# Last stage of a two-layer gated block: 128-row tiles, scaled forms by ScalarE, no clip, residual split between VectorE and GpSimd

## The edit

The stage is written out for 16 tiles of 128 rows in place of a loop over pairs of batches. ScalarE makes both scaled forms from `x` (`Identity` with a factor and an offset for each row), with three buffers for each. VectorE no longer scales and no longer clips; it finishes the right half of the output columns from PSUM (scale and residual in one operation). ScalarE scales the left half and GpSimd adds its residual. `y` has four buffers of one tile, each stored by its own DMA.

```diff
+    TILES, Y_SLOTS, AHEAD = B * TT, 4, 3
...
-        factor = sb("factor", [P, B, TT])
+        factor = sb("factor", [P, 2, B, TT])
+        offset = sb("offset", [P, 2, B, TT])
...
-        scaled = sb("scaled", [P, 2, TT, D])
-        shifted = sb("shifted", [P, TT, D])
-        magic = sb("magic", [P, TT, D])
-        total = sb("total", [P, TT, D])
-        xq = sb("xq", [P, 2, TT, D], BF16)
-        xqT = sb("xqT", [P, 2, KT, S], BF16)
-        y = sb("y", [P, 2, TT, D])
+        scaled = sb("scaled", [P, AHEAD, D])
+        shifted = sb("shifted", [P, AHEAD, D])
+        magic = sb("magic", [P, 2, D])
+        total = sb("total", [P, 2, D])
+        xq = sb("xq", [P, 2, D], BF16)
+        xqT = sb("xqT", [P, 2, D], BF16)
+        y = sb("y", [P, Y_SLOTS, D])
...
         def _(sp):
+            for k in range(TILES):
+                sp.wait_ge(left_ready, k + 1)
+                sp.wait_ge(right_ready, k + 1)
+                sp.dma_start(out[k // TT, k % TT * P:(k % TT + 1) * P, :], y[:, k % Y_SLOTS, :]
+                             ).then_inc(y_stored[k % Y_SLOTS], 16)
...
         def _(pool):
+            for k in range(TILES):
+                left = slice(0, HALF_N)
+                pool.wait_ge(left_scaled, k + 1)
+                nc.gpsimd.tensor_tensor(y[:, k % Y_SLOTS, left], y[:, k % Y_SLOTS, left], rows_of(k, left), ALU.add
+                                        ).then_inc(left_ready, 1)
...
         def _(pe):
+            def transposes(k):
+                pe.wait_ge(rounded, k + 1)
+                if k >= 2:
+                    pe.wait_ge(xqT_ready, k - 1)
+                for kt in range(KT):
+                    last = nc.tensor.transpose(psT[:, k % 2, kt * P:(kt + 1) * P], xq[:, k % 2, kt * P:(kt + 1) * P],
+                                               ident16[:, :])
+                last.then_inc(psT_full, 1)
+
+            def products(k, h):
+                if k >= 2:
+                    pe.wait_ge((left_scaled, right_ready)[h], k - 1)
+                for kt in range(KT):
+                    last = nc.tensor.matmul(psY[:, k % 2, h, :], xqT[:, k % 2, kt * P:(kt + 1) * P],
+                                            quant.weight[:, kt, h * HALF_N:(h + 1) * HALF_N],
+                                            start=(kt == 0), stop=(kt == KT - 1))
+                last.then_inc(psY_full, 1)
+
+            transposes(0)
+            for k in range(TILES):
+                pe.wait_ge(xqT_ready, k + 1)
+                products(k, 0)
+                if k + 1 < TILES:
+                    transposes(k + 1)
+                products(k, 1)
...
         def _(dve):
+            nc.vector.tensor_scalar(factor[:, 1], quant.rstd[:, :, :], quant.scale[:, 0:1], FP8_SHIFT, ALU.mult, ALU.mult
+                                    ).then_inc(factors_ready, 1)
+            dve.wait_ge(factors_ready, 2)
+            for m in range(2):
+                nc.vector.scalar_tensor_tensor(offset[:, m], quant.mean[:, :, :], -1.0, factor[:, m], op0=ALU.mult, op1=ALU.mult
+                                               ).then_inc(factors_ready, 1)
...
-            def round_and_clip(b, u):
-                dve.wait_ge(xqT_ready, 2 * b + 1)
-                for t in range(TT):
-                    dve.wait_ge(total_ready, TT * b + t + 1)
-                    fp8_minus_rounded(nc, xq[:, u, t, :], magic[:, t, :], total[:, t, :]).then_inc(rounded, 1)
-                dve.wait_ge(rounded, TT * b + TT)
-                fp8_clip(nc, xq[:, u, :, :].rearrange("p t d -> p (t d)")).then_inc(quantised, 1)
...
+            def exponent(k):
+                if k >= 2:
+                    dve.wait_ge(rounded, k - 1)
+                dve.wait_ge(shifted_ready, k + 1)
+                fp8_magic(nc, magic[:, k % 2, :], shifted[:, k % AHEAD, :]).then_inc(magic_ready, 1)
+
+            def add_exponent(k):
+                dve.wait_ge(magic_ready, k + 1)
+                fp8_add_magic(nc, total[:, k % 2, :], magic[:, k % 2, :], scaled[:, k % AHEAD, :]).then_inc(total_ready, 1)
+
+            def round_tile(k):
+                dve.wait_ge(total_ready, k + 1)
+                if k >= 2:
+                    dve.wait_ge(psT_full, k - 1)
+                fp8_minus_rounded(nc, xq[:, k % 2, :], magic[:, k % 2, :], total[:, k % 2, :]).then_inc(rounded, 1)
+
+            def finish_right(k):
+                right = slice(HALF_N, D)
+                dve.wait_ge(psY_full, 2 * k + 2)
+                if k >= Y_SLOTS:
+                    dve.wait_ge(y_stored[k % Y_SLOTS], 16 * (k // Y_SLOTS))
+                nc.vector.scalar_tensor_tensor(y[:, k % Y_SLOTS, right], psY[:, k % 2, 1, :], out_scale[:, 0:1], rows_of(k, right),
+                                               op0=ALU.mult, op1=ALU.add).then_inc(right_ready, 1)
+
+            exponent(0)
+            for k in range(TILES):
+                add_exponent(k)
+                if k + 1 < TILES:
+                    exponent(k + 1)
+                round_tile(k)
+                if k >= 2:
+                    finish_right(k - 2)
+            for k in range(TILES - 2, TILES):
+                finish_right(k)
...
         def _(act):
+            act.wait_ge(factors_ready, 4)
+
+            def scale(k):
+
+                b, t = k // TT, k % TT
+                if k >= AHEAD:
+                    act.wait_ge(total_ready, k - AHEAD + 1)
+                for m, dst in enumerate((scaled, shifted)):
+                    last = nc.scalar.activation(dst[:, k % AHEAD, :], rows_of(k), ACT.Identity, bias=offset[:, m, b, t:t + 1],
+                                                scale=factor[:, m, b, t:t + 1])
+                last.then_inc(shifted_ready, 1)
+
+            def copy_transposed(k):
+                act.wait_ge(psT_full, k + 1)
+                if k >= 2:
+                    act.wait_ge(psY_full, 2 * (k - 1))
+                nc.scalar.copy(xqT[:, k % 2, :], psT[:, k % 2, :]).then_inc(xqT_ready, 1)
+
+            def scale_left(k):
+                act.wait_ge(psY_full, 2 * k + 1)
+                if k >= Y_SLOTS:
+                    act.wait_ge(y_stored[k % Y_SLOTS], 16 * (k // Y_SLOTS))
+                nc.scalar.mul(y[:, k % Y_SLOTS, 0:HALF_N], psY[:, k % 2, 0, :], out_scale[:, 0:1]).then_inc(left_scaled, 1)
+
+            for k in range(AHEAD):
+                scale(k)
+            copy_transposed(0)
...
+            for k in range(TILES):
+                if k + AHEAD < TILES:
+                    scale(k + AHEAD)
+                if k + 1 < TILES:
+                    copy_transposed(k + 1)
+                scale_left(k)
```

More of the change, by code:

```diff
@@ L2227, in ffn1_stage @@
+        shifted = sb("shifted", [P, AHEAD, D])
[4 more added lines that the diff above has]
+        y = sb("y", [P, Y_SLOTS, D])
         psT = es.enter_context(nc.psum_tensor("q_psT", [P, 2, 2 * HALF_N], BF16))
-        psY = es.enter_context(nc.psum_tensor("q_psY", [P, 4, HALF_N], F32))
+        psY = es.enter_context(nc.psum_tensor("q_psY", [P, 2, 2, HALF_N], F32))
         ident_ready = sem("ident_ready")
@@ L2231, in ffn1_stage @@
         factors_ready, out_scale_ready = sem("factors_ready"), sem("out_scale_ready")
[L2232 to L2239, removed]
+        shifted_ready, magic_ready = sem("shifted_ready"), sem("magic_ready")
@@ L2241, in ffn1_stage, with rows_of @@
+        total_ready, rounded = sem("total_ready"), sem("rounded")
+        psT_full, xqT_ready, psY_full = sem("psT_full"), sem("xqT_ready"), sem("psY_full")
+        left_scaled, left_ready, right_ready = sem("left_scaled"), sem("left_ready"), sem("right_ready")
+        y_stored = [sem(f"y_stored{m}") for m in range(Y_SLOTS)]
         block = es.enter_context(nc.Block())
+        def rows_of(k, cols=slice(0, D)):
+            return x[:, k // TT, k % TT, cols]
         @block.sync
         def _(sp):
-            for u in range(2):
-                sp.sem_inc(y_stored[u], 1)
@@ L2255, in _ @@
+            for m in range(Y_SLOTS):
+                sp.wait_ge(y_stored[m], 16 * (TILES // Y_SLOTS))
         @block.gpsimd
@@ L2260, in _ @@
             nc.gpsimd.tensor_copy(ident16[:, :], sh.ident[:, :]).then_inc(ident_ready, 1)
-            with pool.Fori(0, PAIRS) as i:
-                for u in range(2):
-                    b = 2 * i + u
-                    for t in range(TT):
[L2265 to L2270, removed]
+            for k in range(TILES):
[3 more added lines that the diff above has]
+                                        ).then_inc(left_ready, 1)
         @block.tensor
@@ L2274, in _ @@
             pe.wait_ge(ident_ready, 1)
[L2276 to L2303, removed]
@@ L2305, in _ @@
-            with pe.Fori(0, PAIRS - 1) as i:
-                body(i, False)
-            body(PAIRS - 1, True)
+            def transposes(k):
[6 more added lines that the diff above has]
+                last.then_inc(psT_full, 1)
@@ L2314, in _ @@
             quant.scale_of(nc, dve, 0, 2).then_inc(quant.steps, 1)
```

(27 more changed lines are left out.)

## The program it belongs to

```python
def _L1_ffn_ref(x, weight):            # weight [1024, 1024]
    x2 = x.reshape(-1, K)
    x_scale = _compute_scale(x2)       # 448 / max(max|t|, 1e-12), over all of t
    w_scale = _compute_scale(weight)
    x_fp8 = _quantize_fp8(x2, x_scale) # clip(t * scale, -448, 448).astype(float8_e4m3fn)
    w_fp8 = _quantize_fp8(weight.T, w_scale)
    out = jnp.matmul(x_fp8.astype(jnp.float32), w_fp8.T.astype(jnp.float32))
    out = out * (1.0 / x_scale * (1.0 / w_scale))
    return out.reshape(B, S, N)
...
x = x + jnp.tanh(g_ffn[1]) * _L1_ffn_ref(_layernorm(x, axis=-1), L1_ffn_weight)
```

## The kernel as it stood

| | before |
|---|---|
| time, median of 3 runs | 1594.15 us (1594.08 to 1596.73) |
| the profiled execution: its time, its span | 1592.97 us, 1591.2 us |
| the last product of the stage before, the last stage's scale | before 1476 us, about 1480 us |
| last clip on VectorE ends (chain of waits) | 1570.6 us |
| last product ends, last add on GpSimd ends | 1584.5 us, 1586.6 us |
| VectorE's clip L123, 128x2048, bf16: x8, mean | 10.3 us, 1284 ns |
| VectorE's scaling L2328, 128x1024: x16, mean | 16.0 us, 1042 ns |
| ScalarE's shift L2378, 128x1024: x16, mean | 16.1 us, 1048 ns |
| ScalarE's copy L2372, 128x1024, bf16: x16, mean | 15.4 us, 1014 ns |
| ScalarE's output L2392, 128x512: x32, mean | 21.8 us, 690 ns |
| TensorE's granted clock, 1546 to 1550.7 us, 1550.7 to 1558.2 us | 0.50, 0.93 of full speed |
| TensorE busy in the same two stretches | 1.88 of 4.66 us, 7.50 of 7.50 us |

### One profiled run, no edit

The page is one execution under the profiler, slowest core; times in us unless marked ns, Lnnn a source line. Parts: engine busy times, 40 slices in busy tenths (PEclk is TensorE's granted clock), DMA queues, the critical chain, the costliest instruction groups (busy, mean ns, idle before and its releaser), DMA issues. The chain is left out here.

```text
span 1591.2 us, 29871 instructions
## 1 busy us (share of the span) xinstructions
PE 1415.6 (89%) x10926; PEld 1142.6 (72%) x10926; DVE 1015.6 (64%) x1583; ACT 751.6 (47%) x1911; POOL 460.1 (29%) x483
## 2 busy tenths in 40 slices
PE   6997799999999999869999669999689999995477
PEld 6997798888988988557787558888466666663233
DVE  4352477677777675542323267786278999987894
ACT  4320277677677677731112021221167777774353
POOL 0010010101101100001011013243378888885255
PEclk9998899999999999989999879999899999998688
DMA  6642565365355545564544231200132222220022
GB/s 232 210 161 80 102 147 127 86 143 137 88 140 119 128 106 124 176 221 133 190 155 171 81 134 64 80 17 10 48 85 61 61 61 59 62 59 1 10 96 106
DMA packets 134146, 169.94 MB, mean 107 GB/s; under 512 B 28805, under 2 KB 106437, under 8 KB 134038
## 3 DMA queue, kind: packets, MB, share of 16 engines
q1 hardware_dynamic: 134038, 168.41, 37.8%
HBM read 84.84 MB, written 33.19 MB: 74 GB/s over the span
## 5 line engine op out<-in xcount | busy, mean ns | idle before, releaser
L1115 ACT ACTIVATE a_prob<-a_psS,a_negmax 128x256 f32<-128x256 f32 x512 | 236.7, 482 | 157.7 <-DVE a_negmax L1038 157.5
L1038 DVE TENSOR_REDUCE a_negmax<-a_psS 128x4 f32<-128x1024 f32 x128 | 154.3, 1206 | 68.4 <-PE a_psS L931 66.3
L860 POOL COPY a_recip<-a_recip_head 128x256 f32<-128x256 f32 x64 | 25.6, 400 | 529.9 <-DVE a_recip_head L1083 529.9
L941 PE MATMUL a_psT<-ident,a_prob 128*128 128x128 f32 x1024 | 137.1, 278 | 13.6 <-issue 6.2
L906 PE MATMUL a_psQ<-a_xT_hi,wq_hi 128*128 128x256 f32 x456 | 135.4, 297 | 0.4
L941 PEld LDWEIGHTS a_psT<-ident,a_prob 128*128 128x128 f32 x1024 | 116.1, 143 | 22.5 <-issue 13.1
L1132 ACT COPY a_probT<-a_psT 128x512 f32<-128x512 f32 x208 | 115.5, 608 | 33.7 <-PE a_psT L941 32.8
L906 PE MATMUL a_psQ<-a_xT_lo,wq_hi 128*128 128x256 f32 x456 | 127.7, 280 | 0.0
L906 PE MATMUL a_psQ<-a_xT_hi,wq_lo 128*128 128x256 f32 x456 | 127.5, 280 | 0.0
L1115 ACT ACTIVATION_READ_ACCUMULATOR a_prob<-a_psS,a_negmax 128x1 f32 x512 | 108.9, 213 | 0.0
L1290 PE MATMUL p_psY<-p_w_hi,p_o_hi 128*128 128x512 f32 x256 | 103.0, 402 | 2.5 <-DVE p_o_lo L1318 2.5
(11 more groups left out here) (232 smaller groups left out, 3566.6 us busy)
## 6 DMA issues: line engine op xcount, KB each, us to landing
a_q_stack<-a_q_hi SPq DMA_DIRECT2D x128, 128.0 KB, 2.6
a_q_stack<-a_q_lo SPq DMA_DIRECT2D x128, 128.0 KB, 2.9
c_raw<-lay_ctxT SPq DMA_DIRECT2D x16, 512.0 KB, 5.0
rows<-in_x SPq DMA_DIRECT2D x8, 1024.0 KB, 6.5
scratch_o<-a_oT SPq DMA_DIRECT2D x64, 128.0 KB, 2.1
p_o_lo<-scratch_o SPq DMA_DIRECT2D x8, 1024.0 KB, 5.5
p_x<-in_x SPq DMA_DIRECT2D x8, 1024.0 KB, 7.6
scratch_x<-p_x SPq DMA_DIRECT2D x8, 1024.0 KB, 4.0
```

The costliest lines, as they stand in the source:

```text
L860: nc.gpsimd.tensor_copy(recip[:, t % 2], recip_head[:, t % 2].unsqueeze(3).broadcast_to([P, TT, JH0, HD0])).then_inc(recip_ready, 1)
L941: last = nc.tensor.transpose(psT[:, kt, j * P:(j + 1) * P], prob[:, n % 2, j, kt * P:(kt + 1) * P], ident[:, :])
L1038: nc.vector.tensor_reduce(negmax[:, n % 2, :], psS[:, bank:bank + 2, :].rearrange("p a (j k) -> p (a j) k", k=S), AX_X, ALU.max, negate=Tr ...
L1115: last = nc.scalar.activation(prob[:, n % 2, j, :], psS[:, 2 * (n % 2) + j // 2, (j % 2) * S:(j % 2 + 1) * S], ACT.Exp, bias=negmax[:, n % ...
```

## Forecast, written ahead of the run

VectorE was taken to bound the last stage at 4.4 us a tile: first rounding at 1487.6 us, 15 more tiles to 1553.6, then 5.7 and about 3 us, giving 1562.5 us; the stated forecast was 1566 us, between 1559 and 1576.

## On the chip

The edit saved 2.2% of the run time.

| | before | after |
|---|---|---|
| time, median | 1595.1 us (1594.08 to 1596.73, 4 runs) | 1559.41 us (1557.91 to 1561.66, 4 runs) |
| ratio of the times, 95% interval | | 0.9776 (0.976 to 0.9793) |
| span of the profiled execution | 1591.2 us | 1559.9 us |
| VectorE's first step after the global maximum starts | 1477.72 us | 1481.03 us |
| from there to the end ("the stage" below) | 113.5 us | 78.9 us |

The kernel is 2.2% faster. The stage lost 34.6 us; the stages before it, whose code is the same, ended 3.3 us later in this profiled execution, so the spans differ by 31.3 us.

A forecast was written before the change was run, and what follows sets the result against it.

The forecast's parts named there:

- That VectorE set the pace before, and what was taken off it: Last stage: VectorE sets the pace at 5.44 us a tile; scaling (1.04), clip (0.64) and half of GpSimd's 32 adds go.
- 87.1 us of passes: Last stage before: VectorE's five passes over 16 tiles at 5.44 us each, putting the last clip at 1570.6 us.
- That VectorE would still set the pace, at 4.4 us a tile: Last stage after: VectorE takes 4.4 us a tile, above ScalarE's 3.8 and TensorE's 4.1 at most.
- 3.65 us of passes free of GpSimd: VectorE's tile after, without GpSimd: passes of 0.64, 1.17 and 1.17 us plus some 0.65 us for half the residual.
- 0.68 us for the add beside them: VectorE's cost per GpSimd add, from 22 us put down to 32 adds; 16 adds cost 0.68 us a tile.
- 3.8 us for ScalarE: ScalarE's tile after: two scaled forms at 1.05 us, the copy 1.01 and half of the output 0.69.
- That the cost of an add can be taken as a mean: Each GpSimd add in the last stage was taken to cost VectorE 0.68 us.
- strongest way to the other side: GpSimd's adds stretch each VectorE pass as in their worst places: 6.4 us a tile, 1597 us; slower had chance 0.03.
- The start and the end: First tile rounded at about 1487.6 us; after the last rounding 5.7 us of work and about 3 us of store.
- That TensorE would keep its clock: Last stage after: TensorE's gaps are too short to bring the half clock; it needs 4.1 us a tile at most.

## Afterwards

### Why the prediction was right, and which of its steps were not

"The stage" is the time from VectorE's first step behind the global maximum to the end, 113.5 us before and 78.9 us after. The forecast was 1566 us, the time 1559.4.

1. **That VectorE set the pace before, and what was taken off it: right.** From 1500 to 1548 us of the kernel before VectorE was busy for 45.3 us and TensorE for 32.4. The working was a little loose: 87.1 us of passes, counted from 1480 us, end at 1567.1 and not at 1570.6. VectorE's first pass began at 1478.8 us, and 4.7 us beyond its passes, in which it waited for ScalarE's shifted form, make up the rest. Without the scaling, the clip and half of the adds beside it, VectorE's passes fell from 5.44 to 4.17 us a tile by their durations, and its tile from 6.0 to 3.95 us from start to start. Each part shows when it alone is put back into the new kernel: the clip lengthens the stage by 11.4 us (78.9 to 90.3), the right half's residual on GpSimd by 13.5 us (to 92.4), the scaling by 18.4 us (to 97.3). Only about 9 us of the last is VectorE's work, an estimate from its tile of 5.34 us less the 0.85 us that it waited in each: with the scaling put back ScalarE ran two tiles ahead and no longer three, and its shift stood behind a copy that waited for TensorE. The three do not add up to the gain of 34.6 us and need not: where three engines are level, whatever is added to one shows in full, with its waits.

2. **That VectorE would still set the pace, at 4.4 us a tile: wrong, and mis-sized.** The chain of waits that ended last runs on TensorE, 3.45 us of products and 0.45 us of transposes, 3.90 us a tile at the full clock. VectorE is level with it, at 3.95 us and without a wait from 1502 to 1549 us. With GpSimd's adds left out VectorE had 0.28 us to spare in each tile, yet the tile stayed at 3.90 us and the stage at 78.3 for 78.9 us. The 4.4 us were 3.65 us of passes free of GpSimd (the terms named add up to 3.63), 0.68 us for the add beside them, and 0.07 us of waiting. The new kernel shows 3.53 us from start to start where no add runs (0.67, 1.13, 0.60 and 1.13), 0.43 us for the add (the pass that adds the rounding constant takes 1.63 us with it and 1.22 without), and no waiting. From the first rounding to the last it took 60.1 us for 15 tiles, 4.01 us each; the prediction had 66. Its 3.8 us for ScalarE came out, but by luck (3.74 us from start to start, in the run with an eighth of the products left out, where ScalarE held up the others): it had 1.05 us for each scaled form, which takes 1.24 us by its record, and the records overlap by about as much as was missing.

3. **That the cost of an add can be taken as a mean: wrong in kind.** An add of GpSimd and a VectorE pass with two operands in SBUF, or one of its fast single-operand passes, take turns: the one that starts first finishes, the other is held. With the clip put back into the new kernel, an add that started 0.08 us behind the rounding took 2.26 us in place of 1.27 and then made the clip, 0.43 us undisturbed, take 1.38. With the right half's residual back on GpSimd, two adds a tile, two passes took 2.29 us each in place of 1.22. The prediction's strongest way to the other side had 6.4 us a tile; with one add a tile, and at 1.07 us, what an add cost a pass here, a tile would take 4.6 us (3.53 and 1.07). The change was cheap because its add falls mostly beside the pass that reads PSUM (0.74 us, undisturbed). The Trainium skill, "SBUF — State Buffer", section "SBUF: two separate sides", says that VectorE and GpSimd share a port pair that is "an exclusive lock, not a bandwidth split", that a VectorE operation needs it in a two-port mode or with two SBUF inputs, and that the one that starts first keeps it for the whole instruction. These times agree with it.

4. **The start and the end: right in the main, under-sized at the end.** From the last rounding to the end the prediction had 8.9 us and the trace 10.9, as TensorE was behind VectorE: its last transposes began 1.2 us after the last rounding, and half a tile of older products still followed them. The first rounding came 7.8 us behind the start of the stage (7.6 forecast). Together this took back 2.2 of the 5.9 us that the shorter tile gave. A further 2.3 us of the error came from the place of the stage: the prediction counted from 1480 us, where the profile of the kernel before has VectorE's first step at 1477.7, and so made the old stage, and the saving, too short. The forecast lay 6.6 us above the 1559.4 measured, with the sign and most of the size right; the tile too long and the end too short offset each other in part.

5. **That TensorE would keep its clock: right.** From 1500 to 1548 us the granted clock was 1.00, against 0.86 before. Behind VectorE's last pass it was 1.00 for TensorE's remaining work (1549 to 1556 us), where the kernel before had 0.50 in the first 3.4 us; this cost it some 1.7 us, an estimate from those 3.4 us at half rate.

6. **What the prediction left out: what the order does in the middle.** It gave the single tiles a shorter start and end, and let the middle depend on work alone. With all of the new division of work but batches of two tiles as before, the stage took 98.2 us: of the 34.6 us, 15.3 come with the new work alone, and 19.3 only once it runs by single tiles. In batches no engine was full from 1500 to 1548 us (TensorE 39.7, VectorE 38.3, ScalarE 35.8 of 48 us), the tile took 5.2 us, and TensorE's clock was 0.93 in the mean against 1.00 with single tiles.

The main cause of the gain, then: VectorE, which set the pace, lost the scaling, the clip and half of the adds beside it, and single tiles with buffers ahead let TensorE, VectorE and ScalarE run at the same time. A tile takes VectorE 3.95 us from start to start in place of 6.0, level with TensorE's 3.90 and ScalarE's 3.74, and the stage fell from 113.5 to 78.9 us. Of the 34.6 us, 24.9 lie before VectorE's last rounding or clip (92.9 to 68.0 us) and 9.7 behind it (20.6 to 10.9 us), where one tile is left in place of two. The new work in the old batches gave 11.7 and 3.6 of these, the single tiles the other 13.2 and 6.1.

Three things stay open. The reverse half, single tiles with all of the work of before, was not run; with one part of that work back the stage took 90.3 to 97.3 us, and how much single tiles alone would have gained is not shown. Another order of batches might need less than the 8.9 us that the middle of the batched run lost. And with the scaling put back but ScalarE still three tiles ahead, the cost of the scaling by itself would show. With an eighth of the products and the adds' width left out, the tile fell only to 3.75 us, held by ScalarE: the next gain here needs all three engines relieved.

### What to carry to other kernels

Add up each engine's work per tile before and after the move, by start-to-start steps and not by durations; when the busiest comes level with the others, ask whether the order lets them overlap, as work moved off the bound engine pays in full only then. Place a GpSimd operation beside VectorE passes that read PSUM, not beside those with two SBUF operands or the fast ones: the same add cost VectorE 0.4 us in one place and 1.07 us in another. When an engine waits for another, look at what stands ahead of the awaited operation in that engine's order: with the scaling back on VectorE, ScalarE's shift had its input 5.0 us early and still came 0.85 us too late for VectorE, as it stood behind a copy that waited 2.8 us for TensorE.

### What the runs showed of the hardware

- GpSimd's start depends on something in its program far from the start. With the last stage's 16 adds left out, its first select came at 8.63 us in place of 1.49, the first large load was issued at 9.26 us in place of 4.29, and the last stage began some 8 us later (at 1489.2 for 1481.0 us); with 16 adds of one column the select was back at 1.49 us. One execution of that kernel was traced; all four were long (1567.2 to 1569.3 us). What it waits for, the profile does not show; the length or layout of its instructions is a guess. A total time alone would have told the wrong story of this run.
- ScalarE's two forms take 1.24 us each by their records but start 1.13 to 1.14 us apart, VectorE's passes of 1.22 us 1.13 us apart where nothing holds them: sums of durations overstate a full engine, VectorE's tile by 8% with GpSimd's add (4.26 for 3.95 us) and by 10% without it (3.88 for 3.53 us).
